# A fused residual add from PSUM, two more row sums on GpSimd, and a minimally filtered first convolution

**Profile.** The page is one execution under the profiler, slowest core; times in us unless marked ns, Lnnn a source line. Parts: engine busy times, 40 slices in busy tenths (PEclk is TensorE's granted clock), DMA queues, the critical chain, the costliest instruction groups (busy, mean ns, idle before and its releaser), DMA issues. The chain is left out here.

```text
span 8848.4 us, 176962 instructions
## 1 busy us (share of the span) xinstructions
PE 7150.5 (81%) x51825; PEld 4480.6 (51%) x51825; DVE 6812.1 (77%) x13929; ACT 5005.2 (57%) x9632; POOL 5064.5 (57%) x5911
## 2 busy tenths in 40 slices
PE   6799799998989898998989899477777777777770
PEld 2588677776767666776767544122222222222220
DVE  7677699999999999999999511377777777777773
ACT  3222288888888888888888521244444444444441
POOL 1100166666666666666666511377777777777770
PEclk8899899999999998999999899788888888888885
DMA  5422287887877787877778577777777777777778
GB/s 215 133 71 71 81 185 175 180 181 169 181 177 171 172 178 169 181 176 172 179 171 178 154 218 199 190 230 228 229 230 230 227 230 228 230 229 227 229 225 319
DMA packets 659301, 1684.71 MB, mean 190 GB/s; under 512 B 77735, under 2 KB 85671, under 8 KB 648367
## 3 DMA queue, kind: packets, MB, share of 16 engines
q1 hardware_dynamic: 404575, 819.38, 39.1%
q0 software_dynamic: 226384, 806.38, 31.1%
q10 hardware_dynamic: 27648, 50.34, 1.5%
HBM read 1425.35 MB, written 250.46 MB: 189 GB/s over the span
## 5 line engine op out<-in xcount | busy, mean ns | idle before, releaser
L987 PE MATMUL s_ps_s<-s_fx,s_tent 64*128 64x96 f32 x36864 | 2555.6, 288 | 417.2 <-DVE s_prodp L1153 198.8
L987 PEld LDWEIGHTS s_ps_s<-s_fx,s_tent 64*128 64x128 f32 x36864 | 2303.9, 196 | 1071.8 <-ACT s_tent L1049 749.7
L1656 POOL DMA_INDIRECT f_got<-table,f_index x2312 | 2276.4, 985 | 744.2 <-issue 727.4
L1733 DVE SCALAR_TENSOR_TENSOR f_samp<-f_got,f_wts,f_samp 128x128 f32<-128x128 f32 x6912 | 1975.8, 348 | 631.1 <-ACT f_samp L1590 572.9
L914 POOL TENSOR_TENSOR s_prodp<-s_prodp 128x128 f32<-128x128 f32 (+1 forms) x1792 | 1236.3, 690 | 1198.7 <-DVE s_prodp L1153 981.1
L1044 ACT ACTIVATE s_dist<-s_px,s_jcol 128x512 f32<-128x512 f32 x2304 | 1622.0, 704 | 361.4 <-DVE s_x L1127 299.8
L1153 DVE TENSOR_TENSOR s_prod<-s_ps_s,s_roww 128x768 f32<-128x768 f32 (+1 forms) x1536 | 1480.2, 995 | 128.8 <-PE s_ps_s L987 125.5
L1049 ACT ACTIVATE s_tent<-s_dist 128x512 f32<-128x512 f32 x2304 | 1424.3, 618 | 178.5 <-PE s_ps_s L987 177.1
L1166 DVE TENSOR_REDUCE s_samp<-s_prod 128x128 f32<-128x768 f32 (+1 forms) x1536 | 1516.6, 988 | 0.0
L1590 ACT ACTIVATE f_samp<-f_got,f_wts 128x128 f32<-128x128 f32 x2312 | 738.3, 390 | 1224.4 <-DMA f_got<-table,f_index 1184.6
L1546 PE MATMUL f_ps_t<-f_ident,f_samp 128*128 128x128 f32 x2304 | 422.3, 312 | 687.3 <-DVE f_samp L1733 686.8
(11 more groups left out here) (189 smaller groups left out, 7030.2 us busy)
## 6 DMA issues: line engine op xcount, KB each, us to landing
s_px<-px_pos SPq DMA_DIRECT2D x1152, 512.0 KB, 6.8
table<-n_turned POOLq DMA_DIRECT2D x64, 1024.0 KB, 25.6
f_got<-table,f_index POOLq DMA_INDIRECT x2312, 3.8
o_win<-off SPq DMA_DIRECT2D x66, 330.0 KB, 3.0
f_win<-h SPq DMA_DIRECT2D x65, 330.0 KB, 5.5
s_fx<-fx SPq DMA_DIRECT2D x128, 160.0 KB, 7.4
f_y<-y SPq DMA_DIRECT2D x64, 320.0 KB, 4.3
ym_pos<-o_ym POOLq DMA_DIRECT2D x65, 288.0 KB, 2.4
```

The lines of the kernel that those rows point to most:

```text
L987: ins = nc.tensor.matmul(out, tent[own, l % 3, t * 128:(t + 1) * 128], fx[own, j, r0:r0 + count, g:g + CPG], start=True, stop=True)
L1656: pool.indirect_dma_start(got[:, g, t], None, table, bass.IndirectOffsetOnAxis(index[:, j, q:q + 1], 0)).then_inc(got_ld[g], 16)
L1733: ins = nc.vector.scalar_tensor_tensor(out, src, w, out, ALU.mult, ALU.add)
```

**Timings so far.**

- time, median of 3: 8857.85 us (8843.65 to 8861.22)
- time of the profiled execution: 8850.01 us
- its span: 8848.4 us
- its mean granted clock of TensorE: 0.892

**Computes.**

```python
def _L0_conv_ref(feat_l, feat_s, w_atten, w_fsm, w_off, w_cm, b_cm, w_dcn, b_dcn):
    ...
    feat_arm = jnp.einsum('bchw,oc->bohw', xg, w_fsm)
    ...
    out = _deform_conv_v2(feat_up, off_y, off_x, mask, w_dcn, b_dcn)   # adds b_dcn
    return jax.nn.relu(out) + feat_arm

def _L1_conv_ref(x, w_off, b_off, w_d, b_d, w1, b1, g1, beta1, w2, b2, g2, beta2):
    offset = conv3x3(x, w_off, b_off)
    d_out = deform_conv3x3(x, offset, w_d, b_d)
    out = jax.nn.relu(batchnorm(conv3x3(x, w1, b1), g1, beta1))
    out = batchnorm(conv3x3(out, w2, b2), g2, beta2)
    return jax.nn.relu(d_out + out)

x = x + _L0_conv_ref(_gn(x), ...)
x = x + _L1_conv_ref(_gn(x), ...)
```

**Modification.**

- The bias of the deformable convolution is added in the first stage to the residual tile. In the sampling stage the tail is then max(sum, -bias) + residual tile, one operation of VectorE that reads the sum in PSUM, so ScalarE's activation falls away. This add is placed behind step 9 of the next strip instead of 16, and the store behind step 16 instead of 20.
- GpSimd sums the rows in 14 of 36 steps (0, 2, 5, 7, ... 30, 32) instead of 12 (0, 3, ... 33). The ten pieces of the row weights now go behind its sums number 4 to 13, instead of 1 to 10.
- In the norm stage the first convolution makes two output rows from four sums along the rows (minimal filtering): VectorE mixes input rows (4 operations of 264 elements for each strip), TensorE does 12 matmuls of 256 columns instead of 9 of 512, ScalarE copies one of four products with the bias, and VectorE combines them (4 operations of 256 elements). Two buffers of PSUM are used instead of four.

The core of the diff:

```diff
@@ -235,7 +238,7 @@
                         if s < STRIPS:
                             dve.wait_ge(arm_out, STRIPS * n + s + 1)
                             px = slice(s * SPX, (s + 1) * SPX)
-                            ins = nc.vector.tensor_tensor(x_arm[:, px], arm[:, px], x_in[:, j, px], ALU.add)
+                            ins = nc.vector.scalar_tensor_tensor(x_arm[:, px], arm[:, px], b_dcn[:], x_in[:, j, px], ALU.add, ALU.add)
                             ins.then_inc(x_arm_out, 1)
...
@@ -650,11 +653,11 @@
 SBUFS = 4
 HALVES = 2
 ROW_OPS = 5
-FIRST_PIECE = 1
+FIRST_PIECE = 4
 def pool_sums(s, slow):
-    return not slow and s % 3 == 0
+    return not slow and s % 5 in (0, 2) and s < STEPS - 1
...
@@ -1059,9 +1059,7 @@
                             heights(items * i + item + 1, (item + 1) % 2, items // 2 * i + (item + 1) // 2 + 1, s)
                         if l % GP == GP - 1:
                             copy_turned(l // GP - 2)
-                        if not slow and s == 11:
-                            finish(item - 1)
-                        if not slow and s == 20 and not (opens and item == 0):
+                        if not slow and s == 16 and not (opens and item == 0):
                             store(items * i + item - 1, n if item else n - 1, (item - 1) % STRIPS)
                     if slow:
                         copy_turned(taps - 2)
...
@@ -1116,17 +1102,29 @@
             dve.sem_inc(samp_s, SBUFS)
             dve.sem_inc(samp_p, SBUFS)
             dve.sem_inc(arm_free, 1)
+            dve.sem_inc(o_free, 1)
+            dve.wait_ge(w_in, 16 * 7)
+            nc.vector.tensor_scalar(floor[:], b_dcn[:], -1.0, None, ALU.mult).then_inc(floor_s, 1)
+            dve.wait_ge(floor_s, 1)
             def body(slow):
                 items = ITEMS[slow]
                 steps, taps = items * STEPS, items * K
                 def add_arm(st):
-                    dve.wait_ge(act_s, st + 1)
+                    if slow:
+                        dve.wait_ge(total_s, (GENERAL + 1) * st + GENERAL + 1)
+                    else:
+                        dve.wait_ge(o_ps, K * st + K)
                     dve.wait_ge(arm_ld, 16 * st + 16)
                     dve.wait_ge(x1_st, 16 * st + 16)
-                    nc.vector.tensor_tensor(x1[:], act_out[:], x_arm[:], ALU.add).then_inc(x1_s, 1)
+                    src = total if slow else ps_o
+                    nc.vector.scalar_tensor_tensor(x1[:], src[:], floor[:], x_arm[:], ALU.max, ALU.add).then_inc(x1_s, 1)
                     dve.wait_ge(x1_s, st + 1)
                     dve.sem_inc(arm_free, 1)
+                    if not slow:
+                        dve.sem_inc(o_free, 1)
                     nc.vector.bn_stats(x1_stats[:, ds(st, 1)].rearrange("p a k -> p (a k)"), x1[:]).then_inc(stat_s, 1)
                 def turn(i, n, strips, wins, opens):
@@ -1180,7 +1178,7 @@
                             add_rows(l)
                         if slow and l == STEPS + 10:
                             add_item(0)
-                        if not slow and l % STEPS == 16 and not (opens and l < STEPS):
+                        if not slow and l % STEPS == 9 and not (opens and l < STEPS):
                             add_arm(items * i + l // STEPS - 1)
                     if slow:
                         add_item(1)
@@ -1200,7 +1198,6 @@
             with dve.If(flag == 0):
                 body(False)
             with dve.Else():
-                dve.sem_inc(o_free, 1)
                 body(True)
...
-        ps_y = ctx.enter_context(nc.psum_tensor("n_ps_y", [C, 4, 512], F32))
+        ps_y = ctx.enter_context(nc.psum_tensor("n_ps_y", [C, 2, 4, SPX // 2], F32))
...
+            nc.vector.tensor_tensor(w_outer[:], w1[:, 0:3], w1[:, 6:9], ALU.add).then_inc(filters_s, 1)
+            dve.wait_ge(filters_s, 1)
+            nc.vector.tensor_tensor(w_plus[:], w_outer[:], w1[:, 3:6], ALU.add).then_inc(filters_s, 1)
+            nc.vector.tensor_tensor(w_minus[:], w_outer[:], w1[:, 3:6], ALU.subtract).then_inc(filters_s, 1)
+            dve.wait_ge(filters_s, 3)
+            nc.vector.tensor_scalar(w_plus[:], w_plus[:], 0.5, None, ALU.mult).then_inc(filters_s, 1)
+            nc.vector.tensor_scalar(w_minus[:], w_minus[:], 0.5, None, ALU.mult).then_inc(filters_s, 1)
...
+            def mix(st, j, s):
+                dve.wait_ge(y_ps, st + 2)
+                own = h1[:, j, ROWS * s:ROWS * s + ROWS + 2].rearrange("p (i t) w -> p t i w", t=2)
+                e0, e1, o0, o1 = own[:, 0, 0:4], own[:, 0, 1:5], own[:, 1, 0:4], own[:, 1, 1:5]
+                for m, (a, b, op) in enumerate(((e0, e1, ALU.subtract), (o0, e1, ALU.add),
+                                                (e1, o0, ALU.subtract), (o0, o1, ALU.subtract))):
+                    ins = nc.vector.tensor_tensor(mixed[:, s % 2, m], a, b, op)
+                ins.then_inc(mixed_s, 1)
...
+                normalize(0)
+                for j in range(2):
+                    n = 2 * i + j
+                    def combine(s):
+                        st, b = STRIPS * n + s, s % 2
+                        dve.wait_ge(shared_s, st + 1)
+                        if s == 0:
+                            dve.wait_ge(y1_stored, n + 1)
+                            dve.sem_inc(spare, 1)
+                        nc.vector.tensor_tensor(even[:, b], shared[:, b], ps_y[:, b, 0], ALU.add)
+                        nc.vector.tensor_tensor(odd[:, b], shared[:, b], ps_y[:, b, 3], ALU.subtract).then_inc(sums_s, 1)
+                        if s + 2 < STRIPS:
+                            mix(st + 2, j, s + 2)
+                        dve.wait_ge(sums_s, st + 1)
+                        out = y1[:, j, s].rearrange("p (i t w) -> p t i w", t=2, w=W)
+                        own_rows = lambda t: t.rearrange("p (i w) -> p i w", w=W)
+                        nc.vector.tensor_tensor(out[:, 0], own_rows(even[:, b]), own_rows(ps_y[:, b, 2]), ALU.add)
+                        nc.vector.tensor_tensor(out[:, 1], own_rows(odd[:, b]), own_rows(ps_y[:, b, 2]), ALU.subtract).then_inc(y1_s, 1)
+                    def stats(s):
+                        st = STRIPS * n + s
+                        dve.wait_ge(y1_s, st + 3)
                         dve.sem_inc(spare, 1)
                         nc.vector.bn_stats(y1_stats[:, ds(st, 1)].rearrange("p a k -> p (a k)"), y1[:, j, s]).then_inc(stat_s, 1)
+                    mix(STRIPS * n, j, 0)
+                    mix(STRIPS * n + 1, j, 1)
+                    for s in range(STRIPS):
+                        combine(s)
+                        if s:
+                            stats(s - 1)
+                        if j == 0 and s == STRIPS // 2:
+                            normalize(1)
+                    stats(STRIPS - 1)
...
+                        pe.wait_ge(mixed_s, STRIPS * n + s + 1)
                         pe.wait_ge(y1_s, STRIPS * n + s + 1)
-                        for t in range(9):
-                            rows = h1[:, j, ROWS * s + t // 3:ROWS * s + t // 3 + ROWS, t % 3:t % 3 + W]
-                            ins = nc.tensor.matmul(ps_y[:, s % 4], w1[:, t], rows, start=(t == 0), stop=(t == 8))
+                        for m, w in enumerate((w1[:, 0:3], w_plus, w_minus, w1[:, 6:9])):
+                            for x in range(3):
+                                ins = nc.tensor.matmul(ps_y[:, s % 2, m], w[:, x], mixed[:, s % 2, m, :, x:x + W],
+                                                       start=(x == 0), stop=(x == 2))
                         ins.then_inc(y_ps, 1)
...
-                        act.wait_ge(y_ps, STRIPS * n + s + 1)
-                        act.wait_ge(stat_s, STRIPS * n + s + 1)
-                        if s == 0:
-                            act.wait_ge(y1_stored, n + 1)
-                        nc.scalar.activation(y1[:, j, s], ps_y[:, s % 4], ACT.Identity, bias=b1[:]).then_inc(y1_s, 1)
+                        act.wait_ge(y_ps, STRIPS * n + s + 4)
+                        act.wait_ge(y1_s, STRIPS * n + s + 1)
+                        nc.scalar.activation(shared[:, s % 2], ps_y[:, s % 2, 1], ACT.Identity, bias=b1[:]).then_inc(shared_s, 1)
```

More of the change, by code:

```diff
@@ L79, in phase_prepare @@
         w_off = sb("a_woff", [C, 2, C])
+        b_dcn = sb("a_bdcn", [C, 1])
         g_avg = sb("a_gavg", [C, C])
@@ L139, in _ @@
             for dst, src in ((w_att[:], d["w_attT"]), (w_fsm[:], d["w_fsmT"]), (g_avg[:], d["g_avg"]),
-                             (ident[:], d["ident"]), (w_off[:, 0], d["w_offT"][0]), (w_off[:, 1], d["w_offT"][1])):
+                             (ident[:], d["ident"]), (w_off[:, 0], d["w_offT"][0]), (w_off[:, 1], d["w_offT"][1]),
+                             (b_dcn[:], d["b_dcn"])):
                 sp.dma_start(dst, src).then_inc(w_in, 16)
@@ L157, in _ @@
             dve.sem_inc(x_used, 2)
+            dve.wait_ge(w_in, 112)
             with dve.Fori(0, B // 2) as i:
@@ L261, in _ @@
         def _(pe):
-            pe.wait_ge(w_in, 96)
```

(60 more changed lines are left out.)

**Forecast.** VectorE was taken to bound a sampling strip at about 57 us, TensorE close behind at 54.5; the norm stage by TensorE, then transfers. Sampling -50 and norm -60 sum to -110 us, near 8750; predicted 8755 us, range 8640 to 8865.

**Outcome.** The edit cost 1.4% of the run time.

The changed kernel takes 8978.1 us (8972.58 to 8988.26) beside 8850.75 us of the kernel before: 1.0143 times as long, 95% interval 1.0125 to 1.0161. The forecast was 8755 us, so the change made the kernel 127 us slower where it was to make it about 95 us faster.

The account below looks back on a forecast made before the run.

Parts of the forecast that it names:

- The residual add straight from PSUM, earlier, and the store seven steps behind it: Sampling stage: add 2.03 to 0.7 us, most of ScalarE's 4.8 us wait gone; with the two moved sums, -2.5 us a strip.
- Two more row sums on GpSimd: Sampling stage: two of 24 row sums leave VectorE, -0.94 us each; with the add, VectorE falls to 53.8 us a strip.
- The late last piece: Sampling stage: row weights end at step 32, not 30; ScalarE waits about 4 us more; 1.7 us a strip taken back.
- Together: Sampling stage: -2.5 us and 1.7 us taken back make net -0.8 us a strip, -50 us over 64 strips.
- The norm stage: Norm stage: fewer TensorE passes, transfers limiting an image to about 60 us; -9 us an image, -70 us, net -60 us.
- the 10 us given back for filters and clock: Norm stage: 10 us of the 70 us gain returned for new filters and lower clock, leaving -60 us.
- two limits: Norm stage: 14.8 MB of loads and stores hold an image near 60 us; each image begins with a chain through VectorE.
- The strongest way to slower: Late row weights cost 3.5 us a strip, not 1.7, and DMA leaves the norm stage only 30 us; near 8895 us; slower 0.14.

**Why the prediction was wrong.**

The main cause of the slowdown: the last piece of the row weights, which GpSimd makes between its sums, stands two steps later and close behind another piece, and ScalarE, with one buffer for the heights, stands still for it for 5.7 us in every strip (367.6 us over the stage, 76.0 before), just ahead of its seven longest steps. The heights' row of the whole program, before and after:

```profile
L1029 ACT ACTIVATE s_pa<-s_ym,s_wintab 128x288 f32<-128x288 f32 x455 | 367.5, 810 | 118.5 <-POOL s_roww L893 76.0 <-DMA s_ym<-ym_pos 23.7 <-issue 18.7
```

```profile
L1032 ACT ACTIVATE s_pa<-s_ym,s_wintab 128x288 f32<-128x288 f32 x455 | 364.7, 804 | 400.2 <-POOL s_roww L896 367.6 <-DMA s_ym<-ym_pos 23.6 <-issue 9.0
```

Moving the pieces forward by two sums, with all else of the change kept, took the kernel from 8978 to 8723 us; a second buffer for the heights, with the pieces left where they are, took it to 8685 us.

Point by point, in us a strip of the sampling stage (64 strips):

- **The residual add straight from PSUM, earlier, and the store seven steps behind it: right.** With GpSimd's sums and pieces placed as before it alone changed the stage by -127.1/64 = -2.0, where the forecast's -2.5 left 0.6 for it beside the sums (TensorE's granted clock, from 2000 to 4000 us, rose from 0.94 to 0.97 with it). ScalarE's wait for the add (299.8 us over the whole stage before) is gone, and the add takes 0.74 instead of 2.03 us.
- **Two more row sums on GpSimd: wrong in sign.** I counted VectorE's two reductions, 1.9 us, as a gain, and put -2.5 on them and the add together. VectorE's work did fall, from 57 to 54 us a strip with the add, but with the pieces moved forward by two sums, so that ScalarE waits for none, the stage with 14 sums took 3831.8 us, and with 12 sums in every third step (pieces to step 30) 3773.4 us: the two sums cost 58.4 us, +0.9 a strip. With the pieces left late and two buffers for the heights the stage took 3819.3 us, 45.9 more than with 12 sums (20 if the 26 us by which that execution lay above its median are taken off), so it is not the place of the pieces alone. At equal waits the price is higher, since ScalarE still waited 84.4 us for pieces in the kernel with 12 sums: at the seven tenths worked out below that is 59 us more, an estimate of +1.8 a strip in all.

  A likely cause: the gaps between GpSimd's sums became uneven, two and three steps, while a sum and one of the two last pieces take 4.1 us together, more than two steps of VectorE, so GpSimd runs behind: TensorE waited 71.2 us of 2,000 for sums before its transposes with 14 sums and not at all with 12. That this wait is the cause was read from the waits and not tried; TensorE's granted clock differed too (0.95 with 14 sums, 0.97 with 12), and so did the order of the sums, and no run parts them.
- **The late last piece: the mechanism right, the size wrong, and this is the step that failed.** I saw that the piece moves from step 30 to 32 and that ScalarE would stand about 4 us longer (measured 5.7 beside 1.2, so 4.5), but gave back only 1.7 of it. Taking the wait away altogether, by moving the pieces alone, gives (4089.6 - 3831.8)/64 = 4.0, by the second buffer alone (4089.6 - 3819.3)/64 = 4.2. That is seven tenths of the 5.7 us, and in the kernel before, with its pieces one sum later, 211.9 us more of this wait made the stage 150.0 us longer, again seven tenths. At that rate the added 4.5 us cost 3.2 (an estimate), where the forecast had 1.7. No working stood behind the 1.7. What it left out: ScalarE's 83% hides two rates. Without a height a step takes it 1.1 us and it gains on the others; with one it takes 1.7 us, longer than VectorE's 1.5 to 1.6 us (54 to 57 us of work in 36 steps), for seven steps. A lead lost ahead of those seven steps is not made good within them. This reason is read from the durations; the price itself is measured. TensorE's granted clock moved with the wait (0.92, and 0.95 with the pieces forward or the second buffer), so the 4.0 us hold what the lower clock adds, and no run parts the two.
- **Together**: -127.1 + 58.4 + 257.8 = +189.1 us, or -2.0 + 0.9 + 4.0 = +2.95 a strip to rounding, where the forecast had -50 us and -0.8. Of the 3.75 us between them 2.3 lie in the late piece (4.0 for 1.7) and 1.4 in the add and the two sums (-1.1 for -2.5). How much falls to each depends on the order in which the parts are taken, as the estimate at equal waits shows.
- **The norm stage: right in size and in kind, with two misses that cancel.** Forecast -60, measured -56.3 us. The image's period, from the stores of the image, went from (5559.9 - 5053.1)/7 = 72.4 to (5702.2 - 5244.8)/7 = 65.3 us, -7.1 where I said -9; and of the 10 us given back for filters and clock nothing shows, since eight times -7.1 is already -57. TensorE's work fell by 18.7 us an image, but the period did not follow. The two kernels over those seven images (busy time of TensorE, its weight loads, VectorE, ScalarE, GpSimd, then granted clock, DMA share, GB/s):

```profile
5053.00:5560.00 507.00, 492.57 (x1302) 227.21 (x1301) 58.46 (x71) 95.52 (x125) 74.73 (x71) 0.98 0.74 196
```

```profile
5245.00:5702.00 457.00, 361.51 (x1665) 310.67 (x1663) 221.70 (x548) 86.66 (x127) 68.70 (x70) 0.88 0.83 218
```

TensorE went from 97% to 79% busy, its granted clock from 0.98 to 0.88, and DMA from 74% to 83%. The forecast named two limits, the transfers and a chain through VectorE at the start of each image. The waits of the new stage from 5245 to 5702 us show both, though no run tried either: the wait for the previous image's stores, through the DMA-issuing queue of GpSimd (56.8 us, 135.2 in the kernel before over the same images), and TensorE's waits for VectorE, which are new:

```profile
DVE n_h L1321 <- POOLq L1452: 56.8, 3, 21.2
PE n_ps_y L1379 <- DVE n_y L1346: 51.9, 3, 19.6
...
PE n_ps_y L1379 <- DVE n_mixed L1308: 38.9, 7, 7.3
```

The strongest way to slower that the forecast named was the late row weights at 3.5 us a strip, with a norm stage that gains only 30 us, ending near 8895 us. The first half came true, at 4.0 us or by the estimate above 3.2; the second did not, the norm stage gained 56.3. What took the time past 8895, and past the 8865 us at which the range ended, is mostly that the two sums cost time where they were to give it.

**What to carry to other kernels.**

An engine that is busy 83% on average can still set the pace in the stretch where its steps are longest; ask what it is waiting for just ahead of that stretch, and do not take most of a delay there for idle time: here seven tenths of it were lost. Where helper work is threaded through another engine's slots, changing the slots moves the helper's last piece, and its position can be worth more than the work that was moved: here it cost 4.0 us a strip, where two sums fewer on VectorE could save at most 1.9. One more buffer at the place of the wait (8685 us) cured it at least as well as moving the pieces (8723 us). Moved work has its own price in the order of the slots: GpSimd with 12 evenly spaced sums gave 8668 us, with 14 uneven ones 8723 us with the pieces moved forward.

**What the runs showed of the hardware.**

The residual add, VectorE adding two tiles of 128 x 512 from SBUF, took 2.03 us (median 2020 ns, 693 to 2301 ns) in the kernel before and 0.73 us (median 726 ns) in the same code with GpSimd's pieces one sum later. GpSimd and VectorE of the kernel before at one such add:

```profile
3062.84 2.32 POOL L886 TENSOR_TENSOR s_pb<-s_pa,s_pb 128x1008 f32<-128x1008 f32 x1
```

```profile
3063.70 2.01 DVE L1127 TENSOR_TENSOR s_x<-s_actout,s_xarm 128x512 f32<-128x512 f32 x1
```

The add began while GpSimd was in a 2.32 us addition and ended at 3065.71, 0.55 us after GpSimd's end at 3065.16: as if it did its work only when the other was done. By the Trainium skill, "SBUF — State Buffer", section "Who interferes with whom", a VectorE instruction with two inputs in SBUF contends with a GpSimd instruction that reads SBUF; the ports that the two share are an exclusive lock, and whoever issues first has them for the whole instruction while the other blocks. The trace agrees, with these 0.55 us and with 2.01 us for an add that takes 0.69 us at its shortest. In the fused form, with one of its inputs in PSUM, the add took 0.74 us in each of the four runs that had it (735 to 752 ns), and in the first stage, with GpSimd free of additions, the same operation took 0.74 us where the plain add took 0.69. So the 1.3 us that the fused form saved was this block and no faster operation. Moving the pieces by one sum saved it too, though it cost more elsewhere (8992.54 us).
